# Fetching two of a turn's 119 chunks row by row on SP's queue instead of by GpSimd's gathers

## The edit

Of each turn's 7 x 17 chunks, the last chunk of periods 3 and 6 is no longer gathered by GpSimd. SP loads its 128 node numbers to one partition (`names`), one turn ahead, reads them into registers, eight at a time, and starts one transfer of one row (1 KB) for each into a tile of its own (`fetched`). The 128 rows of a chunk are spread over three periods of SP's program: periods 0 to 2 for the chunk of period 3, and 3 to 5 for that of period 6. TensorE waits for 128 transfers of such a chunk instead of for one gather.

```diff
--- before.py
+++ after.py
@@ -41,6 +41,7 @@
 NB = len(BATCH)
 BANKS = 3
 
+FETCH = ((3, 0, 3), (6, 3, 3))
 BACK = 2
 TAIL = 4
 
@@ -122,7 +123,7 @@
                         bfull, wxs, slT)
             release()
             with ExitStack() as scope:
-                main_pass(nc, scope, sb, ps, sem, passed, x, dst, typ, table, sums, mid, ident, ones, acc,
+                main_pass(nc, scope, sb, ps, sem, passed, x, src, dst, typ, table, sums, mid, ident, ones, acc,
                           srcs, keys, w_sb, start_row, flag, bfull, wxs, slT, tok, tok_sum)
             release()
         with ExitStack() as scope:
@@ -512,11 +513,13 @@
             nc.tensor.matmul(p_small[0:1, 0:1], bad_row[:, :], ones[0:MC, 0:1], start=True, stop=True).then_inc(bad_ps, 1)
 
 
-def main_pass(nc, scope, sb, ps, sem, passed, x, dst, typ, table, sums, mid, ident, ones, acc,
+def main_pass(nc, scope, sb, ps, sem, passed, x, src, dst, typ, table, sums, mid, ident, ones, acc,
               srcs, keys, w_sb, start_row, flag, bfull, wxs, slT, tok, tok_sum):
 
     rows = sb(scope, "a_rows", [P, CPT, D])
     idx = sb(scope, "a_idx", [P, TPT, CPT], U32)
+    fetched = sb(scope, "f_rows", [P, len(FETCH), D])
+    names = sb(scope, "f_names", [1, len(FETCH), P], I32)
     spot = sb(scope, "a_spot", [P, CPT, KEYS])
     count = sb(scope, "a_count", [P, P])
     p_chunk = ps(scope, "ap_chunk", [P, BANKS, 512])
@@ -563,6 +566,8 @@
     consts = sem("a_consts")
     idx_ok = sem("a_idx_ok")
     gathered = [sem(f"a_gathered{c}") for c in range(CPT)]
+    names_in = [sem(f"f_names_in{n}") for n in range(len(FETCH))]
+    fetch_in = [sem(f"f_fetch_in{n}") for n in range(len(FETCH))]
     built = sem("a_built")
     summed = sem("a_summed")
     added = sem("a_added")
@@ -650,6 +655,38 @@
         sp.sem_inc(passed, 1)
         sp.dma_start(mid[bass.ds(t * P, P), :], sx[:, k, :]).then_inc(sx_out[k], 16)
 
+    def by_name(k, c):
+
+        own = [n for n, (at, _, _) in enumerate(FETCH) if at == k and c == CPT - 1]
+        return own[0] if own else None
+
+    def by_list(i, k, c):
+
+        if c < CPT - 1:
+            return i * TPT + k + 1
+        return i * (TPT - len(FETCH)) + k + 1 - len([at for at, _, _ in FETCH if at <= k])
+
+    def load_names(sp, i, n):
+
+        q = (i * TPT + FETCH[n][0]) * CPT + CPT - 1
+        sp.dma_start(names[0:1, n, :], src[bass.ds(q * P, P)].rearrange("(a e) -> a e", a=1)).then_inc(names_in[n], 16)
+
+    def fetch(sp, i, n, part):
+
+        at, _, parts = FETCH[n]
+        if part == 0:
+            sp.wait_ge(names_in[n], i * 16 + 16)
+            behind(sp, summed, ((i - 1) * TPT + at + 1) * CPT)
+            sp.sem_inc(passed, 1)
+        e0, e1 = part * P // parts, (part + 1) * P // parts
+        for e in range(e0, e1, 8):
+            many = min(8, e1 - e)
+            _, row = nc.values_load_multi_w_load_instructions(
+                names[0:1, n, e:e + many], engines=(ENG.SP,), min_val=0, max_val=NP - 1,
+                skip_runtime_bounds_check_because="the sources are numbers of nodes")
+            for b in range(many):
+                sp.dma_start(fetched[e + b:e + b + 1, n, :], table[bass.ds(row[b], 1), :]).then_inc(fetch_in[n], 16)
+
     def tile_dve(dve, i, k, n, general=False):
 
         t = i if general else i * TPT + k
@@ -1028,8 +1065,15 @@
                 def turn(i, first, last):
                     for k in range(TPT):
                         load_own(sp, i, k)
+                        for n, (_, begin, parts) in enumerate(FETCH):
+                            if begin <= k < begin + parts:
+                                fetch(sp, i, n, k - begin)
+                            if k == begin + parts and not last:
+                                load_names(sp, i + 1, n)
                         period(i, k)
 
+                for n in range(len(FETCH)):
+                    load_names(sp, 0, n)
                 several(sp, TURNS, turn, 2)
                 for k in range(TAIL):
                     period(TURNS, k)
@@ -1055,6 +1099,8 @@
                         pool.wait_ge(idx_ok, p + 1)
                         pool.sem_inc(passed, 1)
                         for c in range(CPT):
+                            if by_name(k, c) is not None:
+                                continue
                             if not (first and k == 0):
 
                                 pool.wait_ge(summed, (p - 1) * CPT + c + 1)
@@ -1197,13 +1243,17 @@
                     for n, (c0, c1) in enumerate(BATCH):
                         if c == c0:
                             pe.wait_ge(built, p * NB + n + 1)
-                    pe.wait_ge(gathered[c], p * 16 + 16)
+                    n = by_name(k, c)
+                    if n is None:
+                        pe.wait_ge(gathered[c], by_list(i, k, c) * 16)
+                    else:
+                        pe.wait_ge(fetch_in[n], (i + 1) * P * 16)
 
                     back = BANKS if c >= BANKS else min(b for b in range(1, CPT) if (c - b) % CPT % BANKS == c % BANKS)
                     if not (first and k == 0 and c < BANKS):
                         pe.wait_ge(added, q - back + 1)
                     for h in range(DH):
-                        e = nc.tensor.matmul(p_chunk[:, c % BANKS, h * KEYS:(h + 1) * KEYS], rows[:, c, h * P:(h + 1) * P],
+                        e = nc.tensor.matmul(p_chunk[:, c % BANKS, h * KEYS:(h + 1) * KEYS], (rows[:, c, :] if n is None else fetched[:, n, :])[:, h * P:(h + 1) * P],
                                              spot[:, c, :], start=True, stop=True)
                     e.then_inc(summed, 1)
```

## The computation

```python
x = x + gnn(layernorm(x), weight, sl_w, sl_b, edge_index, edge_type_8, 12500)
# gnn(h, ...):
src, dst = (edge_index[0], edge_index[1])
hW = jnp.einsum('nd,rde->rne', h, weight)            # 8 relations
msg = hW[edge_type, src]
m = jax.ops.segment_sum(msg, dst, num_segments=num_nodes)
deg = jnp.maximum(jax.ops.segment_sum(ones, dst, num_segments=num_nodes), 1.0)[:, None]
return h @ sl_w.T + sl_b + m / deg
# then: x = x + ffn(layernorm(x)), with a softmax over 64 slices in each of 8 heads
```

## Baseline

| | before |
|---|---|
| time, median of 3 runs | 2537.3 us |
| the profiled execution's own time | 2539.05 us |
| its span | 2537.2 us |
| TensorE (PE) busy | 2268.2 us, 89% |
| VectorE (DVE) busy | 1388.5 us, 55% |
| ScalarE (ACT) busy | 867.2 us, 34% |
| GpSimd (POOL) busy | 1694.1 us, 67% |
| gathers of line 1062 | 1666, starting from 149.0 to 2263.7 us; min 945, median 949, max 1463 ns |
| queue q0 (software, the gathers) | 79968 packets, 218.47 MB |
| queue q1 (hardware, SP's) | 74781 packets, 137.09 MB |
| mean granted TensorE clock | 0.98 |

### Profiler output for the unedited kernel

One profiled execution on the slowest core, in us unless ns is written; L12 is line 12 of the kernel. 1 busy time (PEld: TensorE's weight loads), 2 busy tenths in 40 slices (PEclk: granted clock), 3 DMA queues, 4 the chain that ended last, 5 costly groups with the idle time before them and its releaser, 6 DMA issues. The chain is left out here.

```text
span 2537.2 us, 50525 instructions
## 1 busy us (share of the span) xinstructions
PE 2268.2 (89%) x13186; PEld 1954.9 (77%) x13186; DVE 1388.5 (55%) x3969; ACT 867.2 (34%) x2389; POOL 1694.1 (67%) x1797
## 2 busy tenths in 40 slices
PE   1268999999999999999999999999999999996999
PEld 0257888887888878788887888888788788884788
DVE  7834555555655556555555656555555555552222
ACT  1001444443433434344444434434344344442000
POOL 2057777777777777777777777777777777750630
PEclk9999999999999999999999999999999999997899
DMA  7833444444444444444444444444444444444982
GB/s 221 273 116 103 136 136 135 135 136 129 138 138 129 136 136 136 138 134 136 137 136 136 136 138 133 136 129 136 136 135 137 136 136 136 135 103 163 341 277 77
DMA packets 169192, 372.26 MB, mean 147 GB/s; under 512 B 38099, under 2 KB 86364, under 8 KB 168862
## 3 DMA queue, kind: packets, MB, share of 16 engines
q0 software_dynamic: 79968, 218.47, 30.3%
q1 hardware_dynamic: 74781, 137.09, 16.3%
q10 hardware_dynamic: 14112, 12.85, 1.5%
HBM read 304.04 MB, written 64.23 MB: 145 GB/s over the span
## 5 line engine op out<-in xcount | busy, mean ns | idle before, releaser
L1062 POOL DMA_INDIRECT a_rows<-table,a_idx x1666 | 1608.1, 965 | 511.9 <-issue 361.6
L1206 PE MATMUL ap_chunk<-a_spot,a_rows 128*128 128x96 f32 x6664 | 930.0, 279 | 136.5 <-DVE acc L1146 68.8
L1206 PEld LDWEIGHTS ap_chunk<-a_spot,a_rows 128*128 128x128 f32 x6664 | 880.4, 195 | 209.7 <-DVE acc L1146 93.0
L1146 DVE TENSOR_TENSOR acc<-acc,ap_chunk 128x192 f32 x1666 | 586.7, 352 | 749.7 <-PE ap_chunk L1206 680.0
L1221 PE MATMUL ap_acc<-w_sb,acc 128*128 128x257 f32 x3136 | 770.7, 388 | 1.1 <-DVE s_sx L674 1.1
L1221 PEld LDWEIGHTS ap_acc<-w_sb,acc 128*128 128x128 f32 x3136 | 574.6, 193 | 70.4 <-issue 1.3
L737 ACT ACTIVATE s_hT<-sp_x 128x256 f32<-128x256 f32 x98 | 37.7, 384 | 715.6 <-PE sp_x L776 715.6
L744 ACT ACTIVATE s_ex<-s_lg,s_least 128x64 f32<-128x64 f32 x784 | 261.3, 334 | 37.4 <-DVE s_least L702 37.4
L1126 DVE TENSOR_TENSOR a_spot<-a_count,keys 128x384 f32<-128x384 f32 (+1 forms) x392 | 226.5, 578 | 1.1 <-issue 1.0
L804 PEld LDWEIGHTS sp_tok<-s_xn,s_sw 128*128 128x128 f32 x784 | 149.3, 191 | 65.7 <-issue 47.0
L732 ACT ACTIVATE s_xT<-sp_x 128x256 f32<-128x256 f32 x98 | 37.7, 384 | 459.3 <-PE sp_x L788 459.3
(11 more groups left out here) (151 smaller groups left out, 1352.7 us busy)
## 6 DMA issues: line engine op xcount, KB each, us to landing
mid<-s_sx SPq DMA_DIRECT2D x98, 384.0 KB, 3.3
o_sl<-mid SPq DMA_DIRECT2D x98, 384.0 KB, 6.4
a_rows<-table,a_idx POOLq DMA_INDIRECT x1666
p_x<-in_x SPq DMA_DIRECT2D x14, 896.0 KB
table<-p_hn SPq DMA_DIRECT2D x14, 896.0 KB, 8.3
s_bs<-in_x SPq DMA_DIRECT2D x98, 128.0 KB, 3.2
s_hrow<-table SPq DMA_DIRECT2D x98, 128.0 KB, 4.5
out<-o_ot ACTq DMA_DIRECT2D x98, 128.0 KB, 3.9
```

The source lines that it names most:

```text
L1062: pool.indirect_dma_start(out=rows[:, c, :], out_offset=None, in_=table, in_offset=bass.IndirectOffsetOnAxis(ap=idx[:, k, c:c + 1], axis=0 ...
L1146: nc.vector.tensor_tensor(a, a, p_chunk[:, c % BANKS, 0:KW].rearrange("p (a l) -> p a l", l=LOC), ALU.add).then_inc(added, 1)
L1206: e = nc.tensor.matmul(p_chunk[:, c % BANKS, h * KEYS:(h + 1) * KEYS], rows[:, c, h * P:(h + 1) * P], spot[:, c, :], start=True, stop=True)
```

## Expected

The prediction took GpSimd's gathers to set the pace, with TensorE next and SP nearly idle. From 2537 us it took 35 us for gathers saved and added 5 us for add waits: 2507 us, range 2495 to 2560 us.

## On the chip

Change in run time: +15.1%.

The changed kernel takes 2920.38 us, the median of 4 runs (2916.25 to 2922.25), beside 2537.86 us of the kernel before on the same chip: a ratio of 1.151, with a 95% interval from 1.149 to 1.152, or 382.5 us more.

What follows compares the result with a forecast made beforehand.

Steps and rivals of the forecast that it cites:

- GpSimd never stands still before the change, and so sets the pace: Before the change, gathers follow each other 0.3 us apart; 119 at 1.265 us take 150.5 us of a 151.0 us turn.
- a one-row transfer costs SP 0.35 to 0.45 us: On SP's queue, 256 one-row transfers a turn, 43 in each of six periods, were estimated at 0.35 to 0.45 us each.
- with its register loads a part stays under a period: On SP, a part takes 15 to 19 us and, with register loads, should stay under 21.2 us, though closely.
- The way to the other side that was named: On SP, registers and address arithmetic make a row 0.62 us, a turn about 160 us, kernel near 2660 us; slower 0.20.
- the latency of the rows is hidden: Fetched rows are due only at the last chunk of the third period on, so their latency costs nothing.
- two gathers less give 35 us, of which 30 us stay: On GpSimd, 2.53 us less a turn, 35.4 us over 14 turns; waits for VectorE's adds eat 5 us.
- its 143.9 us of work: TensorE, next behind GpSimd, is busy 143.9 us a turn; a turn of 148.5 us still holds it, at 97%.
- I took most of the waits for adds for GpSimd's doing: TensorE's waits for VectorE's adds, 5.1 us a turn, were called partly its own; they were let eat 5 us of gain.

## Looking back

### Why the prediction was wrong

The forecast was 2507 us, 30 us faster; the kernel took 2920.38 us, 382.5 us longer. The main cause is SP's queue. With the one-row transfers of the two chunks and the register loads for them its instructions fill 180 us of every turn of the loop, where a turn took 151 us before. Shown by this: with the same transfers but every register load starting at a multiple of eight names the kernel took 2571.6 us; with every load off such a place it took 3081.2 us; with one register load to a part of 43 rows instead of six, less register arithmetic, and all 3,584 transfers, it took 2521.9 us.

- **That GpSimd never stands still before the change, and so sets the pace.** The first half is right as a reading: no gap between gathers above 0.3 us, 1.265 us a gather, 150.5 us of a turn of 151. That GpSimd alone sets the pace does not follow from it, as the step on the gain shows.
- **That a one-row transfer costs SP 0.35 to 0.45 us.** Right: 0.424 us, made of 0.228 us for the transfer, 0.066 us for the register arithmetic and move, and the time between instructions. 256 rows are 108.5 us.
- **That with its register loads a part stays under a period.** This step failed, and it decided the outcome. A part of a chunk (43 rows) was to stay under a period of 21.2 us, though closely; the loads had no term of their own in the sum. A part with SP's other work took 25 to 31 us beside a period of 21.6 us. The loads were left out: 36 a turn, those of eight numbers 0.78 us each from a multiple of eight and 1.93 us from elsewhere, 53 us in all. Left out too was the queue's own work of some 19 us a turn: the loads and stores of each tile, the node numbers, and the turn of the loop. 108.5 + 53 + 19 for the rest is 180 us. The way to the other side that was named, 0.62 us a row by registers and address arithmetic, is almost what came, (108.5 + 53) / 256 = 0.63 us. It was given a chance of 0.20, and its time of 2660 us was too low since it took SP's turn as 160 us, without the 19 us.
- **That the latency of the rows is hidden.** Right while SP keeps up: with one chunk a turn TensorE has no wait for fetched rows. In the change SP is late, and so are its transfers.
- **That two gathers less give 35 us, of which 30 us stay.** Too large, and a second miss, which would have counted had SP kept up. With one chunk fetched instead of two, so that SP kept up, 13.1 us were won. With two fetched, but one register load to a part, 14.7 us were won. Two and four gathers left out without any fetching gave 4.8 and 11.1 us. The last of these rows speaks against the forecast, and it could be read before the change, among TensorE's waits from 400 to 2200 us:

```profile
PE ap_chunk L1206 <- DVE acc L1146: 61.1, 85, 1.1
PE ap_chunk L1206 <- DVE a_spot L1126: 24.2, 10, 2.6
PE ap_chunk L1206 <- issue: 3.0, 3, 1.6
PE ap_chunk L1206 <- DMA a_rows<-table,a_idx: 2.7, 8, 0.6
```

In 1,800 us TensorE waited 2.7 us for gathered rows, so faster gathers had almost nothing to shorten. What it waited for was VectorE's adds, 61.1 us or 5.1 us a turn, and once a turn of the loop, ten times, some 2.4 us at the loop's edge. The profile puts these ten down to the 0/1 matrices, but TensorE's own branch lies over them (the one from 1059.3 us takes 3.75 us, and the next matmul starts at 1063.43 us), so they may be the branch's:

```profile
L69 PEldq COMPARE_BRANCH  x11: 79/3647/3892, 605.7 to 2118.3; - x11
```

With its 143.9 us of work this fills the turn of 151 us. I took most of the waits for adds for GpSimd's doing. With four gathers less TensorE's two waits were still 60.6 and 24.8 us, and a turn took 149.2 us instead of 151.1 us (from the first to the last gather), though GpSimd's own work had fallen to 145.5 us.
- **TensorE at a lower clock.** Not in the forecast, and a consequence. In the change TensorE stands still from 1008 to 1027 us and the granted clock falls to 0.5, 1.2 GHz, for the work right behind:

```profile
1008.00:1027.00 19.00, 0.00 (x0) 0.00 (x0) 0.38 (x2) 0.65 (x2) 1.64 (x2) 0.56 0.08 22
1027.50:1034.00 6.50, 2.83 (x12) 2.60 (x13) 0.82 (x2) 0.00 (x0) 1.32 (x1) 0.50 0.60 193
1034.00:1044.00 10.00, 10.00 (x53) 8.87 (x53) 5.41 (x16) 1.87 (x3) 6.00 (x6) 0.82 0.33 89
1044.00:1060.00 16.00, 15.24 (x96) 13.17 (x95) 8.87 (x27) 8.30 (x23) 11.87 (x13) 1.00 0.43 124
```

The clock is the third figure from the right (1.00 is 2.4 GHz); from 1044 us on it is whole again. TensorE is busy 50.2 us longer over the run. Since SP does not wait for it in the main pass, this shortens TensorE's waits for SP's rows rather than adding to the time; that is argued from the waits, no run held the clock.

What stays open is why the kernel with two gathers left out and no fetching (2532.7 us) is slower than the one that also fetches with one load to a part (2521.9 us); they were timed beside different runs of the kernel before, and the intervals of their ratios just overlap. From 451 to 1358 us their traces show the same speed (5226 and 5225 matmuls), from 1600 to 2200 us the slower one does 3458 matmuls against 3495. That TensorE's work and waits leave it a turn of some 149 us is read from the traces; no run took one of those waits away.

### What to carry to other kernels

A queue that looks idle has a budget in instructions, not in bytes: write the sum of a whole loop turn with each kind of instruction in it, the register loads, arithmetic, own transfers and the loop's end too, and hold it against the turn. A row-by-row fetch cost 0.424 us a row here and a load for every eight rows, and the cut points of such a list belong at multiples of eight. Before an engine without gaps is relieved, look at what the next engine waits for. Its work and waits always add up to the turn; what counts is how much of the waits is for the engine to be relieved. Here that was 2.7 of 1,800 us, and relief brought little.

### What the runs showed of the hardware that I had not expected

- A load of eight 4-byte numbers to SP's registers takes 0.78 us if it starts at a multiple of eight in its tile, and 1.93 us otherwise. Three numbers off such a place take 0.93 us, and two take 0.73 us on it and 0.75 us off it, so a bad start costs little where few numbers are loaded. In the changed kernel the slow loads start at places 42 and 85 plus multiples of eight, and in the kernel with the names shifted by one at 1, 43 and 86 plus multiples of eight. A start at a multiple of four that is none of eight was not tried.
- 3,584 single-row transfers on SP's queue do no measurable harm: with them, and SP not full, the kernel took 2521.9 us, and with the same two gathers just left out 2532.7 us. The rows fetched in that run were few and the same ones again; with 1,792 transfers of the right rows the kernel took 2523.5 us.
- At the loop's edge SP stands 3.6 us in the changed kernel (1210.16 to 1213.79 us) and 4.9 us in the one whose loads all start at multiples of eight. The Trainium skill, in "Runtime: NRT & Kernel Launch", section "Instruction fetch mechanics", says that a taken branch to a target outside the engine's two-page window makes it fetch that page first. The gap fits this: SP's next instruction starts 3.1 to 3.6 us behind the branch in the changed kernel, and 0.2 us behind it in the kernel with two gathers left out and no fetching, whose loop is shorter for SP. No run isolates the length of the loop, though.
